# Three reorderings around the turn to the next sequence: exponentials ahead of the value copy, half an output product between two transposes, and a result behind a low part

### Which function is being tuned?

```python
x = x + 0.5 * _L0_ffn_ref(_layernorm(x, axis=-1), ...)
x = x + _L0_attn_ref(_layernorm(x, axis=-1), ...)
x = x + 0.5 * _L0_ffn_ref(_layernorm(x, axis=-1), ...)

# _L0_attn_ref: H = 16 heads, width 64
q = _rope(...(x @ Wq + bq)); k, v = split(x @ Wkv + bkv); k = _rope(...(k))
scores = where(causal, einsum('bhqd,bhkd->bhqk', q, k) * (1.0 / sqrt(64)), -inf)
out = einsum('bhqk,bkhd->bqhd', softmax(scores), v)
return out.reshape(b, s, H * 64) @ Wo + bo
```

### What was edited?

Three calls move; nothing is added or removed. On DVE, in slot 6, the sum of the output piece (`result`) goes behind the query's low part, where it stands in every other slot. On ScalarE, in slot 5, the exponentials of query tile 2 go ahead of the second value copy and of `x_high` (in other slots the order stays, since those two are empty there). On TensorE, in slot 5, the second half of the transposes goes behind the first half of the output product.

```diff
--- before.py
+++ after.py
@@ -1526,14 +1526,11 @@
                 if t.first and p == -1:
                     first_queries()
                     output_bias()
-                early = p == X_TURN + 1 and not t.first
-                if early:
-                    result(j, p - OUT0)
                 if t.has(p + 1):
                     query_low(j, p + 1)
                 if turning:
                     x_low(j + 1)
-                if t.output() and not early:
+                if t.output():
                     result(j, p - OUT0)
                 if p in (X_STATS, X_STATS + 1) and not t.last:
                     statistics(j + 1, range(2 * (p - X_STATS), 2 * (p - X_STATS) + 2))
@@ -1636,13 +1633,14 @@
                     values(j, u)
                 if t.has(p - 1):
                     copy_pt(j, p - 1, 3)
+                if t.has(p):
+                    exps(j, p, 2)
                 for u in t.values()[1:]:
                     values(j, u)
                 if turning:
                     x_high(j + 1, 0)
                     x_high(j + 1, 1)
                 if t.has(p):
-                    exps(j, p, 2)
                     exps(j, p, 0)
                 if norm:
                     normalise(j + 1, (0, 1))
@@ -1811,9 +1809,10 @@
                         values(t, u, half)
                 if turning:
                     transpose_x(j + 1, 0)
-                    transpose_x(j + 1, 1)
                 if out:
                     output(t, p - OUT0, 0)
+                if turning:
+                    transpose_x(j + 1, 1)
                 if turned and p != X_TURN:
                     transposes(t, 3)
                 if out:
```

### Where does the old version spend its time?

How to read it: one execution, slowest core, us unless ns; L and a number is a source line. 1 busy time by engine, 2 the same in 40 slices (tenths; PEclk the granted TensorE clock), 3 DMA queues, 4 the chain that set the end, 5 groups by cost and what they waited for, 6 DMA issues and landing times. The chain is left out here.

```text
span 2505.7 us, 54984 instructions
## 1 busy us (share of the span) xinstructions
PE 2337.2 (93%) x17368; PEld 1812.4 (72%) x17368; DVE 1873.6 (75%) x3259; ACT 1458.8 (58%) x3733; POOL 1495.5 (60%) x1268
## 2 busy tenths in 40 slices
PE   7986899799999999999999999999999969977998
PEld 5752477678888888888788888888888847733676
DVE  6751277579898898888898898898898857731576
ACT  2321244277777777777777777777777723311343
POOL 1100255398788888888888888898888801100442
PEclk9998899899999999999999999999999989997999
DMA  7359665366666666566566566576566554569443
GB/s 255 118 210 385 251 198 159 82 176 170 171 176 177 166 176 176 166 179 173 157 193 171 159 183 173 158 190 171 162 185 168 159 170 180 201 255 366 137 152 105
DMA packets 336759, 460.89 MB, mean 184 GB/s; under 512 B 63200, under 2 KB 273760, under 8 KB 332384
## 3 DMA queue, kind: packets, MB, share of 16 engines
q1 hardware_dynamic: 336480, 457.47, 60.2%
HBM read 279.09 MB, written 111.15 MB: 156 GB/s over the span
## 5 line engine op out<-in xcount | busy, mean ns | idle before, releaser
L1381 POOL TENSOR_TENSOR att_z_sb<-att_z_sb,att_cos 128x512 f32<-128x512 f32 x255 | 360.1, 1412 | 198.7 <-DMA att_zs<-att_z_sb 198.5
L1384 POOL TENSOR_TENSOR att_z_sb<-att_z_sb,att_zs 128x512 f32<-128x512 f32 x255 | 358.9, 1407 | 20.0
L1382 POOL TENSOR_TENSOR att_zs<-att_zs,att_sin 128x512 f32<-128x512 f32 x255 | 357.3, 1401 | 0.0
L1591 ACT ACTIVATE att_last<-att_ps_w,att_nmax 128x512 f32<-128x512 f32 x256 | 173.5, 683 | 226.0 <-DVE att_nmax L1478 198.0
L1591 ACT ACTIVATE att_prob<-att_ps_x,att_nmax 128x384 f32<-128x384 f32 (+1 forms) x512 | 236.3, 482 | 0.0
L1764 PE MATMUL att_ps_p<-att_probT,att_v_sb 128*64 128x384 f32 (+2 forms) x1536 | 194.7, 389 | 6.1 <-DVE att_lastT L1496 6.1
L1008 POOL TENSOR_TENSOR com_b_kblk<-sh_blkmask,sh_kT 128x128 f32<-128x128 f32 x64 | 32.3, 525 | 266.1 <-POOLq L477 219.0
L1389 POOL TENSOR_TENSOR att_kT_lo<-att_z_sb,att_kT_hi 128x512 fp32r<-128x512 f32 x128 | 163.4, 1276 | 30.7 <-ACT att_kT_hi L1577 30.5
L1606 ACT COPY att_probT<-att_ps_p 128x512 f32<-128x512 f32 x256 | 151.3, 591 | 43.1 <-PE att_ps_p L1750 37.5
L1764 PEld LDWEIGHTS att_ps_p<-att_probT,att_v_sb 128*64 128x64 f32 x1536 | 100.5, 137 | 101.2 <-issue 81.0
L180 POOL TENSOR_SCALAR dis_b_veps<-dis_b_mv 128x4 f32<-128x4 f32 x32 | 13.3, 417 | 265.5 <-DVE dis_b_mv L174 265.5
(11 more groups left out here) (231 smaller groups left out, 7265.9 us busy)
## 6 DMA issues: line engine op xcount, KB each, us to landing
att_zs<-att_z_sb SPq DMA_DIRECT2D x512, 128.0 KB, 2.4
last_tile_blocks<-att_last SPq DMA_DIRECT2D x128, 512.0 KB, 3.5
att_got<-last_tile_blocks SPq DMA_DIRECT2D x512, 128.0 KB, 2.9
ffn_w<-in_e_W SPq DMA_DIRECT2D x56, 1024.0 KB, 13.5
att_R<-inverse_sums SPq DMA_DIRECT2D x256, 128.0 KB, 4.3
ffn_wg<-in_e_Wg SPq DMA_DIRECT2D x24, 1024.0 KB, 14.2
x_normalised_transposed<-dis_b_xnT SPq DMA_DIRECT2D x32, 512.0 KB, 2.7
dis_b_x<-in_x SPq DMA_DIRECT2D x16, 512.0 KB, 4.4
```

The source lines that it names most:

```text
L1381: nc.gpsimd.tensor_tensor(z[:, m, i, :], z[:, m, i, :], cos[:], ALU.mult)
L1382: nc.gpsimd.tensor_tensor(zs[:, m, i, :], zs[:, m, i, :], sin[:], ALU.mult).then_inc(sin_s[i].sem, 1)
L1384: nc.gpsimd.tensor_tensor(z[:, m, i, :], z[:, m, i, :], zs[:, m, i, :], ALU.add).then_inc(sum_s[i].sem, 1)
L1591: nc.scalar.activation(dst, src, ACT.Exp, bias=nmax[:, p % 2, qt, hh:hh + 1], accum_out=sums[:, p % 2, hh, qt:qt + 1]).then_inc(exp_s.sem, 1)
```

### What were the times without the change?

| | |
|---|---|
| median of 3 runs | 2509.03 us (2508.13 to 2513.09) |
| the profiled execution | 2508.13 us, its span 2505.7 us, mean granted clock 0.975 |
| TensorE matmul busy | 2337.2 us, 93% |
| DVE busy | 1873.6 us, 75% |
| ScalarE busy | 1458.8 us, 58% |
| GpSimd busy | 1495.5 us, 60% |

### What was expected?

TensorE, 93% busy, was taken to set the pace, so the sum counted its idle time: 5.7 - 1.5 = 4.2 us on 2509.0 us gives 2513 us, range 2507 to 2519.

### Faster or slower?

New time over old: 1.0065, so slower.

| | before | changed |
|---|---|---|
| median, same chip | 2508.58 us (2507.25 to 2513.09) | 2525.11 us (2523.58 to 2527.52) |
| ratio | 1 | 1.0065, 95% interval 1.0049 to 1.0082 |
| span of the profiled execution | 2505.7 us | 2523.7 us |

A forecast was written before the change was run, and what follows sets the result against it.

The forecast's parts named there:

- the turn slot: Slot 5, reached 15 times: the exponentials delay value copy, second transposes and next projection by about 0.38 us, costing 5.7 us.
- the slot after: Slot 6: query's low part fills the vector engine's 0.34 us wait, result comes later; net gain 0.1 us a turn, 1.5 us.
- The other side: Slots 5 and 6: transposes lose nothing, 0.33 us and half of 0.53 us vanish; 9 us gained, 2500 us; faster: chance 0.1.

### Why was the prediction wrong?

The forecast was 2513 us, within 2507 to 2519; the kernel took 2525.1 us against 2508.6 us.

**The main cause** is one that the forecast had booked as a small gain. The attention phase runs in slots, one head pair to a slot; slot 5 is the turn. On the vector engine, in slot 6, the sum of the output piece went behind the query's low part, a subtraction that reads two operands from SBUF, the memory in which both engines have their operands. Where it now stands GpSimd is in the first moments of a 1.3 us operation on SBUF. In one turn it took 1.81 us in place of 0.77, and the sum ended 1.3 us later (14.6 us after the start of the second cast of x, where it had been 13.3). The key projection of slot 7 writes the bank that the sum reads, and the sum had ended 0.48 us before it, with some 0.4 us to spare (0.05 us lie between the two when the projection waits). So TensorE's matmuls stood still ahead of that projection for 0.60 to 0.68 us in 11 turns of 15, and slot 7 grew by 0.81 us in the mean of 14 turns, 11 us in all. With this reordering alone the kernel took 2520.5 us, ratio 1.0045 (1.0027 to 1.0062), which is 11 of the 16.5 us. With the reordering and GpSimd's operations of slot 7 cut from 512 to 8 columns, which leaves out most of the rotation of one head pair, it took 2506.2 us, and with that cut and the old order 2507.1 us: with GpSimd out of the way the order costs nothing that shows.

**Right: the turn slot.** The forecast said that the two exponentials do not fit into ScalarE's idle stretch, push the value copy back by 0.35 us, and with it in series the second transposes, the split of x and the next projection, by 0.38 us (the 0.03 us between the two has no reason given); and that the 0.33 us that TensorE saves ahead of the transposes come back ahead of the projection. Measured: the value copy 0.30 us later, the projection 0.33 us later, the slot of the turn 13.94 us for 13.61, and the matmuls' wait for the low part of x 10.4 us in 15 turns where the wait for the value copy had been 5.0 us. ScalarE's and TensorE's reorderings without the vector engine's took 2514.3 us, ratio 1.0021 (1.0010 to 1.0033), 5 us for the 5.7 forecast. The copy came 0.05 us less late than forecast, mainly since ScalarE's next operation starts 0.48 us after the start of the 0.62 us copy ahead of it, not at its end. ScalarE's order alone makes the slot as long as both do (13.95 us). TensorE's alone, which the forecast did not price by itself, makes it 13.80 us: half an output product outlasts the 0.33 us that it fills.

**Wrong: the slot after.** The step reads: the low part fills the vector engine's 0.34 us wait, its queue gets ahead, the projection may wait some 0.3 us for the later sum, net gain 0.1 us a turn, 1.5 us. Its own two figures leave 0.04 us, and the term has the wrong sign and size: slot 7 grew by 0.81 us, 11 us in all. Filling the 0.34 us wait was real (the low part starts with no wait), but the low part was given the length that it had where it stood, 0.77 us. In the kernel before, the same operation lasts 0.68 to 1.86 us from place to place, and one slot later in the same turn 1.78 us:

```profile
1062.63 1.78 DVE L1456 TENSOR_TENSOR att_qT_lo<-att_z_sb,att_qT_hi 128x512 fp32r<-128x512 f32 x1
```

What an operation costs in a new place has to be taken from rows that stand in such a place. The 0.3 us set against the gain came from the stretch that was filled, not from what the sum had to spare. With GpSimd's operations short the later sum used up 0.14 us of its 0.4 and the projection did not wait at all. The gain, a shorter wait of 0.53 us one slot later, did not come either: in that turn it is 0.53 us in both kernels, and it is a wait of weight loads, where the matmuls stood idle 0.03 us before and 0.04 us after (mean of 15 turns).

**The other side.** The rival named was a speed-up to 2500 us, by waits of 0.33 us and half of 0.53 us that vanish. Half an output product did take the 0.33 us wait of the transposes away, but no time with it, since the next projection waits for the casts and subtractions of ScalarE and the vector engine, not for TensorE's queue: its matmuls wait 0.69 us there now.

**How the trace shows the mechanism.** The low part lasts as long as the rest of GpSimd's running operation and then 0.54 us: 0.23 + 0.54 = 0.77 before, 1.27 + 0.54 = 1.81 after, and likewise 0.25 and 0.79, 0.77 and 1.32 in other turns. In the changed kernel 105 of the 128 low parts began with more than 0.14 us left of a full-width GpSimd operation, and every one of them ended 0.54 to 0.56 us after it. With GpSimd's operations short the low part of slot 6 took 0.68 us every time. It goes the other way as well: GpSimd's multiplication that starts while the low part runs lasts 1.73 us in place of 1.28. The output sum, which reads one operand from PSUM (the accumulators), ran for 0.69 us right through a GpSimd operation (in one turn of the kernel before, 52.15 to 52.84 within 51.68 to 52.98), and in the changed kernel all 128 of these sums took 0.67 to 0.69 us, though 117 of them began inside a GpSimd operation. This agrees with the Trainium skill, "SBUF — State Buffer", section "SBUF: two separate sides": GpSimd and the vector engine share one pair of ports, held by whichever starts first for its whole instruction while the other fully blocks, and a vector operation with two SBUF inputs is among those that need it against a GpSimd operation that reads SBUF. By that rule an operation is not made slower in proportion to the overlap but waits for the other's end, which is what the constant 0.54 us shows here.

### What carries over to other kernels?

Before an operation is moved ahead of one that a busy engine waits for, look at what the neighbour engines run at the new place: a vector operation with two SBUF inputs is priced by what is left of GpSimd's running operation on SBUF plus most of its own time (here 0.54 of 0.68 us). Here it paid to keep a short sum from PSUM, which frees a bank, ahead of it. Compare the delay with what the moved work has to spare before the work that waits for it (here some 0.4 us). Filling an idle stretch of a saturated engine gives time only if the work behind the stretch is released by that engine; if it is released by a chain on other engines, the wait moves to the next point of the chain. Of several reorderings in one change, each term is to be given its own bound, since the one that looks like a small gain can carry most of the loss.

### What was not expected of the hardware?

That a 128x512 subtraction on the vector engine lasts anything from 0.68 to 1.86 us (128 of them in the kernel before) depending on the moment that it starts, with no wait shown: the profile counts the blocked time as busy time of the operation, so no row of the waits names GpSimd. And that the start of the low part falls into step with GpSimd's: in 11 of 15 turns it started 0.03 to 0.11 us after one of GpSimd's rotary operations had (ten times the addition, L1384, once the multiplication by the sines, L1382), so nearly the worst case was the usual one. Why the two start together was not tested.
